# Feed-forward with thirteen of sixteen split weight blocks kept on chip, and neurons counted by levels

**Profiler page.** The page is one execution under the profiler, slowest core; times in us unless marked ns, Lnnn a source line. Parts: engine busy times, 40 slices in busy tenths (PEclk is TensorE's granted clock), DMA queues, the critical chain, the costliest instruction groups (busy, mean ns, idle before and its releaser), DMA issues. The chain is left out here.

```text
span 2001.1 us, 65774 instructions
## 1 busy us (share of the span) xinstructions
PE 1881.6 (94%) x28992; PEld 1617.3 (81%) x28992; DVE 1246.0 (62%) x1482; ACT 865.8 (43%) x1062; POOL 906.4 (45%) x856
## 2 busy tenths in 40 slices
PE   6999999999999999999999999999999896799775
PEld 3989888888889898989888888889897685678664
DVE  4476574848484847566574848484846616643888
ACT  3444454535354544444453535354544223244341
POOL 0283544536272727263544536272726205444562
PEclk9999999999999999999999999999999997799887
DMA  5200110202020202020110202020201302222331
GB/s 204 79 4 11 65 64 13 73 3 73 3 73 3 73 3 73 3 73 15 61 67 9 73 3 73 3 73 3 73 3 65 117 1 76 79 85 95 116 127 53
DMA packets 42573, 108.18 MB, mean 54 GB/s; under 512 B 19008, under 2 KB 19008, under 8 KB 42048
## 3 DMA queue, kind: packets, MB, share of 16 engines
q1 hardware_dynamic: 42304, 103.89, 14.9%
HBM read 95.62 MB, written 6.16 MB: 51 GB/s over the span
## 5 line engine op out<-in xcount | busy, mean ns | idle before, releaser
L356 POOL TENSOR_TENSOR fold<-fold,prob 128x256 f32<-128x256 f32 (+1 forms) x704 | 673.0, 956 | 55.2
L76 PE MATMUL ring<-y_parts,wk_s 128*128 128x402 f32 (+1 forms) x3072 | 608.8, 351 | 3.7 <-PEq L129 3.7
L76 PE MATMUL ring<-wv_s,y_parts 128*128 128x512 f32 (+1 forms) x2496 | 598.2, 397 | 0.0
L76 PEld LDWEIGHTS ring<-y_parts,wk_s 128*128 128x128 f32 x3072 | 552.6, 189 | 19.7 <-issue 6.2
L76 PEld LDWEIGHTS ring<-wv_s,y_parts 128*128 128x128 f32 (+1 forms) x2496 | 455.0, 184 | 113.3
L350 POOL TENSOR_TENSOR fold<-prob 128x256 f32<-128x256 f32 x64 | 63.0, 985 | 751.3 <-ACT prob L393 751.3
L370 ACT ACTIVATE k_sb<-ring 128x402 f32<-128x402 f32 (+1 forms) x256 | 129.5, 506 | 375.9 <-PE ring L76 375.9
L506 DVE TENSOR_TENSOR prob<-prob,diag 128x1024 f32<-128x1024 f32 (+1 forms) x192 | 273.6, 1478 | 8.6 <-ACT diag L389 8.6
L383 ACT ACTIVATE prob<-s_ps 128x1536 f32<-128x1536 f32 (+1 forms) x128 | 200.0, 1562 | 142.5 <-PE s_ps L623 142.5
L393 ACT ACTIVATE prob<-prob 128x1024 f32<-128x1024 f32 (+1 forms) x192 | 205.7, 1121 | 1.0 <-DVE prob L506 1.0
L623 PEld LDWEIGHTS s_ps<-q_sb,k_sb 32*64 32x64 f32 x13312 | 156.9, 130 | 40.5 <-issue 39.9
(11 more groups left out here) (144 smaller groups left out, 1684.7 us busy)
## 6 DMA issues: line engine op xcount, KB each, us to landing
y_raw<-yT SPq DMA_DIRECT2D x48, 804.0 KB, 6.3
f_raw<-w_ffn SPq DMA_DIRECT2D x48, 512.0 KB, 3.2
y_raw<-yT SPq DMA_DIRECT2D x16, 792.0 KB, 9.3
p_x<-x SPq DMA_DIRECT2D x2, 1024.0 KB, 6.8
q_scratch<-p_x SPq DMA_DIRECT2D x4, 512.0 KB, 2.6
q_sb<-q_scratch SPq DMA_DIRECT2D x16, 128.0 KB, 6.9
x_sb<-x SPq DMA_DIRECT2D x4, 512.0 KB, 8.4
v_sw<-y_raw SPq DMA_DIRECT2D x4, 512.0 KB, 9.5
```

The costliest lines, as they stand in the source:

```text
L76: mm = pe.matmul(out, left(a, c), right(b, c), start=(c == 0 and n == 0), stop=(c == DC - 1 and n == 2))
L356: pool.tensor_tensor(acc[0:m], acc[0:m], prob[0:m, i, t, :], ALU.add).then_inc(sum_step, 1)
```

**Old kernel.**

- time, median of 3 runs: 2010.61 us (2007.83 to 2011.08)
- profiled execution, its time and its span: 2002.86 us, 2001.1 us
- busy, whole span: TensorE 94%, VectorE 62%, ScalarE 43%, GpSimd 45%
- first group of blocks, 1780 to 1840 us: TensorE 60.00 of 60 us, VectorE 15.6, granted clock 1.00
- later groups, 1860 to 1960 us: TensorE 76.3 of 100 us, VectorE 88.0, GpSimd 57.2
- end, 1980 to 2001 us: TensorE 1.27 us, VectorE 16.50 us in 28 instructions

**Reference program.**

```python
def _L0_ffn_ref(x, W_fc, W_proj):          # W_fc (2048, 512), W_proj (512, 2048)
    BETA, THRESHOLD, NUM_STEPS = 0.9, 1.0, 5
    h = jnp.square(jax.nn.relu(jnp.einsum('bsd,fd->bsf', x, W_fc)))
    y = jnp.einsum('bsf,df->bsd', h, W_proj)
    def step(mem, _):
        reset = spike_fn(mem - THRESHOLD)              # spike_fn(u) = (u > 0)
        mem_new = BETA * mem + y - reset * THRESHOLD
        return (mem_new, spike_fn(mem_new - THRESHOLD))
    _, spks = jax.lax.scan(step, jnp.zeros_like(y), None, length=NUM_STEPS)
    return jnp.sum(spks, axis=0) / NUM_STEPS

x = x + _L0_xattn_ref(_layernorm(x), ctx_1024, Wq, Wk, Wv, Wp, bp)     # 16 heads of 32
x = x + _L0_attn_ref(_layernorm(x), Wq, bq, Wk, bk, Wv, bv, Wo, bo)    # with an ALiBi bias
x = x + _L0_ffn_ref(_layernorm(x), W_fc, W_proj)
```

**Change tried.**

- Weights: 13 of the 16 split blocks stay on chip over the three groups, 7 in a buffer of their own and 6 in the room of the attention output and its weights. Later groups start where the last one's blocks still lie and load and split three blocks each, 22 splits instead of 48. The raw ring has 3 places (was 4), the hidden ring 3 (was 4); the relu and square buffers lie in the context's room.
- Neurons: with a constant input y the count of spikes in five steps is a staircase in y. Its five levels are computed when the program is built, and the count is the sum of five comparisons: 6 operations a tile instead of 14, two in each block instead of three. Tiles 4 to 7 are compared straight from PSUM; only tiles 0 to 3 are copied out.
- The output weights of self-attention are loaded and split in the stage before, ScalarE after the queries and keys, VectorE after the fifth value tile, and no longer within self-attention.
- In the last part of a batch of cross-attention, the first half of the fourth block's scores is issued before the wait for the output's copy instead of after it.

```diff
@@ -66,6 +66,28 @@
     return at - 1 if at > KEYS else at
+def spike_levels(steps, beta, threshold=1.0):
+    def count(charge):
+        mem, spikes = 0.0, 0
+        for _ in range(steps):
+            mem = beta * mem + charge - threshold * (mem > threshold)
+            spikes += mem > threshold
+        return spikes
+    levels = []
+    for n in range(steps):
+        low, high = 0.0, 2.0 * threshold
+        while True:
+            mid = (low + high) / 2
+            if mid in (low, high):
+                break
+            low, high = (mid, high) if count(mid) <= n else (low, mid)
+        levels.append(low)
+    return levels
@@ -693,11 +715,11 @@
                 values(b, 0)
+                scores(b, 3, 0)
                 if past:
...
                     small_rows(b, 1)
-                scores(b, 3, 0)
                 turn(b, 2)
@@ -817,7 +839,7 @@
-def output_and_qkv(nc, x, bp, attn_w, attn_b, context, x_sb, xnT, qT, kT, v_sb, ident):
+def output_and_qkv(nc, x, bp, attn_w, attn_b, wo, context, x_sb, xnT, qT, kT, v_sb, ident):
@@ -837,6 +859,7 @@
         w_hi, w_lo, full, qk_out, v_out = sem("aw_hi"), sem("aw_lo"), sem("qkv_full"), sem("qk_out"), sem("v_out")
+        wo_in, wo_hi = sem("wo_in"), sem("wo_hi")
         block = ctx.enter_context(nc.Block())
@@ -853,6 +876,8 @@
             sp.dma_start(bv_sb[:], attn_b[2].rearrange("(a d) -> a d", a=1).broadcast_to((P, D))).then_inc(bv_in, 16)
+            sp.wait_ge(w_lo, 3)
+            sp.dma_start(context.w_raw, wo.rearrange("(c p) e -> p c e", p=P)).then_inc(wo_in, 16)
@@ -886,6 +911,8 @@
             units(range(EARLY, QK))
+            act.wait_ge(wo_in, 16)
+            act.activation(context.w_out[:, 0], context.w_raw, ACT.Copy).then_inc(wo_hi, 1)
@@ -908,6 +935,10 @@
                 dve.tensor_tensor(v_sb[:, t, :], bank[t % 4][:], bv_sb[:], ALU.add).then_inc(v_out, 1)
+                if t == TT // 2:
+                    dve.wait_ge(wo_hi, 1)
+                    dve.tensor_tensor(context.w_out[:, 1], context.w_raw, context.w_out[:, 0].bitcast(F32),
+                                      ALU.subtract)
@@ -939,7 +970,7 @@
-def self_attention(nc, qT, kT, v_sb, alibi, wo, context, ident):
+def self_attention(nc, qT, kT, v_sb, alibi, context, ident):
@@ -949,7 +980,7 @@
         sem = lambda n: ctx.enter_context(nc.semaphore(n))
-        wo_raw, att, wo_s = context.w_raw, context.att, context.w_out
+        att = context.att
         CHAIN = 3
@@ -960,7 +991,7 @@
         o_ps = o_banks[:, :, 0:4 * N].rearrange("p a (b i q) -> p a b i q", b=2, i=2)
-        al_in, wo_in, wo_hi, wo_lo = sem("al_in"), sem("wo_in"), sem("wo_hi"), sem("wo_lo")
+        al_in = sem("al_in")
         sw_in = [sem("sa_sw_in0"), sem("sa_sw_in1")]
@@ -975,7 +1006,6 @@
                 sp.dma_start(v_sw[N:P, at, :], v_sb[0:N, at, :]).then_inc(sw_in[half], 16)
-            sp.dma_start(wo_raw, wo.rearrange("(c p) e -> p c e", p=P)).then_inc(wo_in, 16)
@@ -1029,12 +1059,8 @@
                     normal(t - 1)
-                if t == TT:
-                    dve.wait_ge(wo_hi, 1)
-                    dve.tensor_tensor(wo_s[:, 1], wo_raw, wo_s[:, 0].bitcast(F32), ALU.subtract).then_inc(wo_lo, 1)
                 if t >= 3:
                     low(t - 3)
-            dve.wait_ge(wo_lo, 1)
@@ -1065,9 +1091,6 @@
                         exponential(t)
-                if t == TT - 1:
-                    act.wait_ge(wo_in, 16)
-                    act.activation(wo_s[:, 0], wo_raw, ACT.Copy).then_inc(wo_hi, 1)
@@ -1131,9 +1157,13 @@
     ALL = len(GROUPS) * FB
-    OPS = 3 * (STEPS - 1) + 2
-    PER_BLOCK = 3
-    RAW, WS, AS, HS, HB = 4, 5, 2, 4, 4
+    LEVELS = spike_levels(STEPS, BETA)
+    OPS = STEPS + 1
+    PER_BLOCK = 2
+    RAW, OWN, HELD, AS, HS, HB = 3, 7, 13, 2, 3, 4
+    MISSING = FB - HELD
+    LOADS = FB + MISSING * (len(GROUPS) - 1)
+    LEAD = 3
     HALF = OutputAndNorm.HALF
@@ -1142,9 +1172,9 @@
         w_raw = sb("f_raw", [P, RAW, 2 * D])
-        w_s = sb("f_w", [P, WS, 2, 2 * D], F32R)
-        relu = sb("f_relu", [P, AS, 512])
-        sq = sb("f_sq", [P, AS, 512])
+        w_own = sb("f_w", [P, OWN, 2, 2 * D], F32R)
+        relu = context.w_raw[:, 0:2]
+        sq = context.w_raw[:, 2:4]
         h_s = sb("f_h", [P, HS, 2, 512], F32R)
@@ -1152,15 +1182,30 @@
         y_sb = context.rows.rearrange("p (t d) -> p t d", t=TT)
-        acc = context.w_raw
+        acc = y_sb[:, len(GROUPS[0]):]
         w_in = [sem(f"f_w_in{n}") for n in range(RAW)]
-        state = w_raw[:].rearrange("p r (h d) -> p (r h) d", d=D)
         bo_in = sem("bo_in")
...
                                               sem("f_stored"))
+        last_first = sem("f_last_first")
         block = ctx.enter_context(nc.Block())
+        def load_of(n):
+            return n % FB + MISSING * (n // FB)
+        def last_use(load):
+            return load - HELD + (FB - MISSING) * ((load - HELD) // MISSING)
+        def place_of(load):
+            if load % HELD < OWN:
+                return w_own[:, load % HELD]
+            at = (load % HELD - OWN) * 2 * D
+            return context.parts[:].rearrange("p s c m -> p s (c m)")[:, :, at:at + 2 * D]
@@ -1170,7 +1215,7 @@
             sp.dma_start(bo_sb[:], bo.rearrange("(a d) -> a d", a=1).broadcast_to((P, D))).then_inc(bo_in, 16)
-            for n in range(ALL):
+            for n in range(LOADS):
                 if n >= RAW:
@@ -1184,21 +1229,24 @@
                 pool.tensor_tensor(x_sb[:, t, :], x_sb[:, t, :], bo_sb[:], ALU.add).then_inc(norm.biased, 1)
-            for n in range(ALL):
+            for n in range(LOADS):
+                w = place_of(n)
                 pool.wait_ge(w_hi, n + 1)
-                pool.tensor_tensor(w_s[:, n % WS, 1, :], w_raw[:, n % RAW, :], w_s[:, n % WS, 0, :].bitcast(F32),
-                                   ALU.subtract).then_inc(w_lo, 1)
+                pool.tensor_tensor(w[:, 1], w_raw[:, n % RAW, :], w[:, 0].bitcast(F32), ALU.subtract).then_inc(w_lo, 1)
...
             def weights(n):
+                w = place_of(n)
                 act.wait_ge(w_in[n % RAW], 16 * (n // RAW + 1))
-                if n >= WS:
-                    act.wait_ge(y_part, n - WS + 1)
-                act.activation(w_s[:, n % WS, 0, :], w_raw[:, n % RAW, :], ACT.Copy).then_inc(w_hi, 1)
+                if n == OWN:
+                    act.wait_ge(norm.full, TT)
+                if n >= HELD:
+                    act.wait_ge(y_part, last_use(n) + 1)
+                act.activation(w[:, 0], w_raw[:, n % RAW, :], ACT.Copy).then_inc(w_hi, 1)
             norm.act_root(act, 0)
-            for n in range(WS - 2):
+            for n in range(LEAD):
                 weights(n)
@@ -1220,41 +1268,37 @@
                     high(n - 1)
-                if n % FB == AHEAD - 1 and n >= FB or n == ALL:
-                    group = n // FB - 1
-                    act.wait_ge(y_part, (group + 1) * FB)
-                    for t, k in zip(GROUPS[group], BANKS[group]):
+                if n == FB + AHEAD - 1:
+                    act.wait_ge(y_part, FB)
+                    for t, k in zip(GROUPS[0], BANKS[0]):
                         act.activation(y_sb[:, t, :], y_ps[k][:], ACT.Copy).then_inc(y_out, 1)
-                if n + WS - 2 < ALL:
-                    weights(n + WS - 2)
+                if n + LEAD < FB:
+                    weights(n + LEAD)
+                elif n < ALL and n >= FB and n % FB in range(FB // 2, FB // 2 + MISSING):
+                    weights(FB + MISSING * (n // FB - 1) + n % FB - FB // 2)
...
         def _(dve):
-            def neuron(t, k, acc):
-                y, (m0, m1, charge, total) = y_sb[:, t, :], (acc[:, n, :] for n in range(4))
-                step = (k - 1) // 3
-                old, new = (y if step == 0 else (m0, m1)[(step - 1) % 2]), (m0, m1)[step % 2]
+            def neuron(t, k, y, total):
                 if k == 0:
-                    return dve.tensor_scalar(total, y, 1.0, None, ALU.is_gt)
-                if k == OPS - 1:
+                    return dve.tensor_scalar(total, y, LEVELS[0], None, ALU.is_gt)
+                if k == STEPS:
                     return dve.scalar_tensor_tensor(x_sb[:, t, :], total, 1.0 / STEPS, x_sb[:, t, :],
                                                     ALU.mult, ALU.add)
-                if k % 3 == 1:
-                    return dve.scalar_tensor_tensor(charge, old, BETA, y, ALU.mult, ALU.add)
-                if k % 3 == 2:
-                    return dve.scalar_tensor_tensor(new, old, 1.0, charge, ALU.is_gt, ALU.subtract, reverse1=True)
-                return dve.scalar_tensor_tensor(total, new, 1.0, total, ALU.is_gt, ALU.add)
+                return dve.scalar_tensor_tensor(total, y, LEVELS[k], total, ALU.is_gt, ALU.add)
...
                     dve.wait_ge(spike, q)
-                if k == 0:
+                if k == 0 and t < len(GROUPS[0]):
                     dve.wait_ge(y_out, t + 1)
```

(26 more changed lines are left out.)

**Forecast.** After the change TensorE was to bound nearly everywhere, with the end waiting for VectorE. Gains of 41 + 10.5 + 2 + 1 = 54.5 us were to turn 2010.6 into 1956 us, between 1946 and 1968.

**After the run.** Faster: a run takes 3.3% less time than it did.

| | before | after |
|---|---|---|
| time, median | 2009.22 us (2005.3 to 2011.1, 4 runs) | 1941.74 us (1938.4 to 1946.5, 4 runs) |
| profiled execution, its time and its span | 2002.86 us, 2001.1 us | 1942.40 us, 1940.6 us |
| mean granted clock of that execution | 0.973 | 0.984 |

The ratio is 0.9669, with a 95% interval from 0.9649 to 0.9689: 3.3% faster. The predicted 1956 us, range 1946 to 1968, lies above it.

What follows compares the result with a forecast made beforehand.

Steps and rivals of the forecast that it cites:

- the stages ahead: Stages before the feed-forward: 2 us from self-attention's subtraction and 1 us from the scores' wait, 3 us together.
- The main cause: Feed-forward's later blocks: TensorE waits for VectorE's low halves, whose neighbouring neuron operations GpSimd's splits stretch; 41 us gained.
- The reserve in the later groups: Feed-forward's two-tile blocks: 9 us taken off the gain for six remaining splits and the change of groups.
- The first term: Feed-forward's 32 two-tile blocks: each falls from 4.38 to TensorE's own pace of 2.82 us, 50 us gained.
- 26 splits as gone: Feed-forward's two-tile blocks: 26 of 32 GpSimd splits were to disappear from them, leaving six.
- the 1.5 us: Feed-forward's two-tile blocks: average length to which VectorE's 0.68 us neuron operations stretch beside a GpSimd split.
- scores issued ahead of a wait: Cross-attention: the scores' wait for the output, 3.8 us in all, mostly moves to the turn behind; 1 us gained.
- the output weights' subtraction: Self-attention: the 3.84 us subtraction moves to the value phase, where VectorE idles; perhaps 2 us gained.
- The first group of blocks: Feed-forward's first group: bound by TensorE before and after, with the same 16 splits; nothing counted.
- The end: Last two tiles: 28 VectorE operations become 12, 11 us less, plus 0.6 us for the copy, minus about 1; 10.5 us.
- The base: Whole kernel: the time before the change, 2010.6 us, from which the predicted gains were subtracted.
- The way to a slower kernel: All 48 blocks: three raw and hidden buffers string engines together, 16 long blocks lose 4 us each; 2064 us, chance 0.02.

**Why the prediction missed its range on the quick side.**

The prediction said 1956 us, between 1946 and 1968; the kernel after takes 1941.7 us, 3.3% less than before. Its cause and its direction were right, and what failed is the size of its terms, 54.5 us in all where the two traces differ by 60.5 us: the 9 us that it took off the later groups' gain were 3.4 us, so they gained 45.5 us instead of 41, and the stages ahead gained 4.5 us on balance instead of 3. The rest of the miss is that the medians lie further apart (67.5 us) than the two traces.

**The main cause was named rightly.** In the kernel before, GpSimd split one weight block beside nearly every block of the later token groups (28 splits), and a split, about 2.4 us long, held a VectorE operation that read two tensors in SBUF until the split was over. The low half of the hidden units is such an operation or stood behind one, TensorE waited for it, 31.9 us in all, and its matmuls ran at a lower granted clock behind the waits. Keeping 13 of 16 split blocks on chip, with the five neuron steps as they were and the rest of the change in place, shortened the later groups from 136.3 to 99.3 us (1960.9 us in all). The neurons by levels, with all splits as they were, shortened them only to 116.1 us (1976.6 us). Both together give 90.8 us, since TensorE's own work in that stretch, 30 hidden sums and 32 projections at 2.82 us for one of each, is 31 x 2.82 = 87.4 us, and the two gains overlap there.

GpSimd alone is enough for the larger part: with 23 operations of a split's length that compute nothing of use put back on GpSimd, and nothing else, the stretch grew from 90.8 to 105.9 us; with 23 copies put back on ScalarE it stayed at 91.3 us. Of the 25.3 us between levels with all splits (116.1 us) and the kernel after (90.8 us), 10.2 us stay open. The number of GpSimd's operations is not their reason, as 28 long ones lie in the stretch in both. The two later groups by themselves, parted at the end of the second group's last projection:

| kernel | second group | third group |
|---|---|---|
| before | 72.4 us | 63.9 us |
| before, with levels alone | 64.1 | 52.0 |
| after, with the long GpSimd operations put back | 59.9 | 46.1 |
| after, with two short GpSimd operations a block | 54.9 | 42.5 |
| after, with the five neuron steps | 51.5 | 47.8 |
| after | 48.5 | 42.3 |

Of the 10.2 us, 5.9 lie in the third group, in which the kernel after compares tiles 4 and 5 from PSUM and levels alone compares copies in SBUF; that can be their reason. The other 4.3 us lie in the second group, where both compare copies in SBUF. What differs there is the loads, and what starts a GpSimd operation: ScalarE's copy with levels alone, the end of a projection with the operations put back. Neither was tried alone.

A page of the Trainium skill states the rule behind this: by "SBUF — State Buffer", section "Who interferes with whom", a VectorE instruction with two SBUF inputs contends with a GpSimd instruction that reads SBUF, the order of issue decides which of them is blocked, and a VectorE instruction with at most one SBUF input outside its two-port modes is not touched. The traces agree: 0.42 us became 2.56 us beside a split; operations with a PSUM input stayed at 0.68 and 0.42 us beside a busy GpSimd; and where VectorE's had started 0.07 us earlier, GpSimd's took 2.61 instead of 2.40 us.

One SBUF input does not always spare an operation. The first comparison of a tile reads one tensor in SBUF and writes one; alone it takes 0.42 us, beside a split it took 2.09 us in the kernel before, and with levels alone all six of them took 1.70 to 2.12 us.

**The reserve in the later groups was too large.** The prediction put 32 x (4.38 - 2.82) = 50 us on the removed splits and took 9 us off for the six that stay and for the change of groups. The first term was right within 1 us (136.3 - 87.4 = 48.9), and the reserve was not: the stretch lost 3.4 us to all of it (90.8 - 87.4), so the gain was 45.5 instead of 41 us. TensorE waited twice, 2.9 us in all, both times beside the three splits of the second group. The three of the third group cost TensorE nothing: they start at 1909.0 us, and the 12 neuron operations of two tiles, two in each block from the third on, are over at 1906.8 us; each held only a low half, for 0.4 us. Counting operations per group would have shown it.

Two readings of the prediction were off without moving its sum. It took 26 splits as gone from these blocks, and 22 went (28 became 6), as weights are split three blocks ahead. And the 1.5 us that it gave as the average of the neuron steps beside a split is that of one of their three lines; all three lines together took 1.2 us.

**The stages ahead of the feed-forward were sized too low.** The prediction counted 1 us for scores issued ahead of a wait and 2 us for the output weights' subtraction taken out of self-attention, 3 us together; the two traces show 2.7 and 2.5 us for the two stages. Over the traces of all kernels the starts vary by some 2 us each way: cross-attention ended at 1565.3, 1567.4 and 1569.4 us with the old order of the scores and at 1561.4 to 1564.2 us in five kernels with the new one, 4.6 us earlier on average. TensorE's waits between 100 and 1500 us, in the kernel before:

```profile
PE s_ps L623 <- DVE o_sb L515: 3.6, 14, 0.3
PE small_ps L630 <- DVE fold L490: 1.1, 1, 1.1
```

and after:

```profile
PE small_ps L652 <- DVE fold L512: 1.2, 1, 1.2
```

The wait was not passed on to the turn behind the scores, as the prediction had it: the scores' own work covers it, and 3.6 us are gone. That the order of the scores is the cause is read from these rows; it was not tried alone. Nor was the moved subtraction: the stage from the output product of cross-attention to that of self-attention took 150.6 to 150.9 us in three traces with it in self-attention and 145.6 to 148.7 us in five without. The first group of blocks, for which nothing was counted, became 0.7 us longer in this pair, and took 129.3 to 131.0 us in five traces with the new buffers against 128.9 to 129.1 us in three with the old; why, no run shows.

**The end was right.** 16 operations fewer and no copy ahead of them were to give 10.5 us, and the end went from 19.8 to 9.3 us. With levels alone it took 10.2 us, so 9.6 us are the operations and 0.9 us the reading straight from PSUM and the earlier start.

**The base was mixed.** The terms came from an execution of 2002.9 us and were subtracted from a median of 2010.6 us. On the traces the prediction would have read 2001.1 - 54.5 = 1946.6 us against 1940.6 us, off by 6.0 us. By the times it is off by 14.3 us. The medians of four fell by 67.5 us (2009.2 to 1941.7), the spans of the traces by 60.5 us: the profiled execution of the kernel before lay 6.4 us below its median, that of the kernel after 0.7 us above. A further 1.4 us lie between the median of three that was the base and that of four. Ten further executions of the kernel before ran from 2004.8 to 2015.4 us, the profiled one the quickest. So 6 us of the miss are the terms above, and about 8 us are executions of the kernel before that are slower than the one profiled; what they lose, and whether the change takes it away, stays open.

**The way to a slower kernel did not open.** That three raw and three hidden buffers instead of four would string the engines together cost nothing like 4 us in each long block: the first group, with the 16 long blocks, took 129.8 us instead of 129.1 us.

**What to carry to other kernels.**

Where GpSimd and VectorE share a stage, look for VectorE operations whose length jumps from its usual value to the rest of a GpSimd operation; the mean hides it, minimum and maximum show it (one line of the neuron steps of the kernel before took 0.69 us by median and 2.88 us at most). Take the GpSimd work away or give VectorE's operations a PSUM input, before counting VectorE's operations: here 22 fewer splits in a stage, with their loads and copies and with two tiles read from PSUM, were worth 37 us of it, 48 fewer neuron operations alone 20 us. When only some of the held work is left, check whether it still meets an operation that it can hold, and size the terms against the spread of the time that they are subtracted from.

**What the runs showed of the hardware.**

A long GpSimd operation costs more than two short ones of the same width: with two of 128x512 in a block, 1.18 us each, the later groups grew by 6.6 us, with one of 128x1024, 2.5 us, by 15.1 us. A likely reason, not tried, is that TensorE's two blocks of lead cover a hold of 1.2 us more often than one of 2.4 us. The two were started by different waits, so part may be their place. Nearly all that the short ones cost lies in the second group (6.4 us), where the comparisons read two tensors in SBUF; in the third group, where they read PSUM, the short ones cost 0.2 us and the long ones 3.8 us.

A wait of TensorE costs more than its length. Stretches of the kernel before, just behind a wait of 4.0 us and then in undisturbed blocks (length, busy times of PE, PEld, DVE, ACT, POOL, granted clock, DMA share, GB/s):

```profile
1853.00:1857.00 4.00, 3.73 (x13) 3.21 (x14) 3.93 (x8) 1.03 (x1) 0.00 (x0) 0.58 0.44 138
1857.00:1861.00 4.00, 4.00 (x27) 3.68 (x27) 2.79 (x5) 2.06 (x5) 2.91 (x2) 0.99 0.14 27
```

The granted clock was near the lower of its two levels (1.2 and 2.4 GHz) behind the wait, and six matmuls took 2.61 instead of 1.55 us. Over the later groups of before, 136.3 us are 87.4 us of work at full pace, 31.9 us of waits and 17 us more, against 0.5 us more in the kernel after, which waited 2.9 us; the granted clock over these groups was 0.89 before and 1.00 after.
